# Batch 0 multiplied with the base layer while w2 is read, its low-rank part added later

### What is the reference?

```python
# x: (8, 1024, 512) float32, cond: (8, 512); RANK = 8, D = 512
ae = layernorm(cond) * ln_g + ln_b
h = gelu(ae @ w1 + b1)                      # (8, 512)
xw = h @ w2 + b2                            # (8, 2 * 512 * 8): w2 is 16 MB
x_a, x_b = split(xw, 2, axis=-1)            # each reshaped to (8, 512, 8)
layer = base_layer + einsum('bdr,bkr->bdk', x_a, x_b)   # one layer for each batch
y = x + einsum('btc,bco->bto', x, layer)
# then a feed-forward product in fp8, whose scale is the maximum of |y| over all batches
out = x + bf16(quant(y) @ quant(weight).T * scales + bias)
```

### What does the change do?

The base layer is read first, and x of batch 0 before w2. The base layer alone is split into high and low parts (into the buffers of the first layer), and batch 0 is multiplied with it: its first half ahead of the tiles of w2, its second half between them (x_base). When side a of the factors is known, batch 0's rows of it are turned by four products with the identity, and x is multiplied with them (u, 8 rows); when side b is known, u is multiplied with b_stack and added to y of batch 0 (correct, add_corr), one half before batch 1 and one in the middle of it. VectorE adds the base product onto x in place (add_first), since the identity is not yet in the base layer at that time. The maxima of batch 0 are taken in the last batch, and the weight of the second stage is read and scaled two batches later. w2's tiles lie in the buffers 1 to 6 and then 2 and 3 again; the loop of the x stage runs from batch 3. The eight products that only kept TensorE busy before batch 0 are left out, and the small inputs are issued by ScalarE.

```diff
+        a_turned = layer_lo[:, 0, :]
+        u_hi, u_lo = ((layer_lo[:, 1 + n, :], u_second[:, n, :]) for n in range(2))
...
-            return y[:, i, :, :].rearrange("p r (k n) -> p r k n", n=N)
+            return y[:, 1 + i if i < 6 else i - 4, :, :].rearrange("p r (k n) -> p r k n", n=N)
         def w2_source(w2, i):
...
         @block.sync
         def _(sp):
             sp.dma_start(cond_sb, cond).then_inc(cond_in, 16)
+            sp.dma_start(base_sb[:, :, :], base).then_inc(base_in, 16)
             sp.dma_start(w1_sb, w1).then_inc(w1_in, 16)
-            for dst, src in ((g_col[:, :], ln_g), (lb_col[:, :], ln_b),
-                             (b1_col[:, :], b1), (bias_col[:, :], bias)):
-                sp.dma_start(dst, src).then_inc(small_in, 16)
-            sp.dma_start(b2_sb[:, :, :], b2).then_inc(b2_in, 16)
+            sp.dma_start(y[:, 0, :, 0:N], x[0, :, :, 0:N]).then_inc(x_in[0], 16)
+            sp.dma_start(y[:, 0, :, N:T], x[0, :, :, N:T]).then_inc(second_half_in[0], 16)
             for i in range(TILES - 1):
+                if i >= 6:
+                    sp.wait_ge(w2_used, i - 4)
                 sp.dma_start(w2_tile(i), w2_source(w2, i)).then_inc(w2_in[i], 16)
-            sp.wait_ge(h_sum, 1)
+            sp.wait_ge(w2_used, TILES - 5)
             for k in range(2):
                 sp.dma_start(w2_tile(TILES - 1)[:, :, k, :], w2_source(w2, TILES - 1)[:, :, k, :])\
                     .then_inc(w2_in[TILES - 1 + k], 16)
             sp.wait_ge(w2_used, 1)
-            sp.dma_start(base_sb[:, :, :], base).then_inc(base_in, 16)
-            sp.dma_start(y[:, 0, :, 0:N], x[0, :, :, 0:N]).then_inc(x_in[0], 16)
-            sp.dma_start(y[:, 0, :, N:T], x[0, :, :, N:T]).then_inc(x0_in, 16)
+            sp.dma_start(y[:, 1, :, 0:N], x[1, :, :, 0:N]).then_inc(x_in[1], 16)
+            sp.dma_start(y[:, 1, :, N:T], x[1, :, :, N:T]).then_inc(second_half_in[1], 16)
             def load_x(b, par, before):
-                sp.wait_ge(w2_used, b + 1)
-                if before is not None:
-                    sp.wait_ge(x_in[par], before)
+                if b < 4:
+                    sp.wait_ge(w2_used, TILES - 1 if b == 2 else TILES + 1)
+                sp.wait_ge(x_in[par], before)
                 sp.dma_start(y[:, b, :, :], x[b]).then_inc(x_in[par], 16)
...
+            act.wait_ge(base_in, 16)
+            for g in range(2):
+                cols = slice(D // 2 * g, D // 2 * (g + 1))
+                act.activation(layer_hi[:, :, cols], base_sb[:, :, cols], ACT.Copy).then_inc(layer_hi_ready, 1)
+            def split_x_in_two(b, waits):
+                for ready, count in waits:
+                    act.wait_ge(ready, count)
+                for kg, signal in enumerate((first_k_hi[b], x_hi)):
+                    act.activation(part_hi[0][:, 2 * kg:2 * kg + 2, :], y[:, b, 2 * kg:2 * kg + 2, 0:N],
+                                   ACT.Copy).then_inc(signal, 1)
+            split_x_in_two(0, ((x_in[0], 16),))
...
+            split_x(0, 1, 0)
             keep_product(0)
             act.wait_ge(factor_mm, STACKS)
             act.activation(a_stack[:, :, :], ps[:, FACTOR_BANK[0]:FACTOR_BANK[0] + STACKS, :], ACT.Copy)\
                 .then_inc(stack_hi, 1)
-            split_x(0, 0, 0)
+            act.wait_ge(turn_mm, 1)
+            act.activation(a_turned, ps[:, TURN_BANK, :], ACT.Copy).then_inc(turned, 1)
+            for h in range(HALVES):
+                act.wait_ge(u_mm, h + 1)
+                act.activation(u_hi[h], ps[:, U_BANK + h, :], ACT.Copy).then_inc(u_hi_ready, 1)
             keep_product(1)
-            for s in range(STACKS):
-                act.wait_ge(factor_mm, STACKS + s + 1)
-                act.activation(b_stack[:, s, :], ps[:, FACTOR_BANK[1] + s, :], ACT.Copy).then_inc(stack_hi, 1)
+            act.wait_ge(factor_mm, STACKS + 1)
+            act.activation(b_stack[:, 0, :], ps[:, FACTOR_BANK[1], :], ACT.Copy).then_inc(stack_hi, 1)
+            split_x_in_two(1, ((x_in[1], 16), (y_mm, 2), (u_mm, 1)))
...
+            for g in range(2):
+                cols = slice(D // 2 * g, D // 2 * (g + 1))
+                dve.wait_ge(layer_hi_ready, g + 1)
+                dve.tensor_tensor(layer_lo[:, :, cols], base_sb[:, :, cols], layer_hi[:, :, cols].bitcast(f32),
+                                  ALU.subtract).then_inc(layer_lo_ready, 1)
+            def split_x(b, h):
+                dve.wait_ge(x_hi, 2 * b + h + 1)
+                dve.tensor_tensor(part_lo[h][:, :, :], y[:, b, :, N * h:N * (h + 1)],
+                                  part_hi[h][:, :, :].bitcast(f32), ALU.subtract).then_inc(x_lo, 1)
+            split_x(0, 0)
             dve.wait_ge(h_sum, 1)
             for q in range(COLS):
                 last = turn(h_sum_t, ps_h, q)
             last.then_inc(h_turned, 1)
-            def split_w2(i, j):
-                dve.wait_ge(w2_hi, 2 * i + j + 1)
-                dve.tensor_tensor(part_lo[i % 2][:, 2 * j:2 * j + 2, :], w2_half(SPLIT[i], j),
-                                  part_hi[i % 2][:, 2 * j:2 * j + 2, :].bitcast(f32), ALU.subtract).then_inc(w2_lo, 1)
+            split_x(0, 1)
...
+            def add_first(h, g, made, count, signal):
+                dve.wait_ge(made, count)
+                at = y[:, 0, 2 * g:2 * g + 2, N * h:N * (h + 1)]
+                dve.tensor_tensor(at, at, ps[:, 2 * g:2 * g + 2, :], ALU.add).then_inc(signal, 1)
+            def add_corr(h):
+                for g in range(2):
+                    dve.wait_ge(y_kept, 2 * h + g + 1)
+                    add_first(h, g, corr_mm, 2 * h + g + 1, corr_added)
...
             def batch(b, par, last=False):
+                if isinstance(b, int) and b == 1:
+                    add_corr(0)
                 if not last:
                     own_rows(b + 1)
                 split_x(b, 1)
-                if isinstance(b, int) and b == 0:
+                if isinstance(b, int) and b == 2:
                     weight_scale()
+                if last:
+                    for h in range(HALVES):
+                        for g in range(2):
+                            max_y(0, h, g)
                 for g in range(2):
                     max_y(b, 0, g)
+                if isinstance(b, int) and b == 1:
+                    add_corr(1)
...
+            for h in range(HALVES):
+                for g in range(2):
+                    dve.wait_ge(x_lo, h + 1)
+                    add_first(h, g, y_mm, 2 * h + g + 1, y_kept)
             dve.wait_ge(stack_hi, 1)
             for q in (1, 3):
                 last = stack_low(a_stack, slice(0, STACKS), slice(FACTOR_BANK[0], FACTOR_BANK[0] + STACKS),
                                  QUAD * q, QUAD)
             then(last)
             own_rows(0)
-            split_x(0, 0)
-            for s in range(STACKS):
-                dve.wait_ge(stack_hi, 1 + s + 1)
-                stack_low(b_stack, s, FACTOR_BANK[1] + s, 2 * QUAD, 2 * QUAD).then_inc(stack_lo, 1)
+            for h in range(HALVES):
+                dve.wait_ge(u_hi_ready, h + 1)
+                dve.tensor_tensor(u_lo[h], ps[:, U_BANK + h, :],
+                                  u_hi[h].bitcast(f32), ALU.subtract).then_inc(u_lo_ready, 1)
+            dve.wait_ge(turn_mm, 1)
+            own_rows(1)
+            dve.wait_ge(stack_hi, 2)
+            stack_low(b_stack, 0, FACTOR_BANK[1], 2 * QUAD, 2 * QUAD).then_inc(stack_lo, 1)
+            dve.wait_ge(first_k_hi[1], 1)
+            dve.tensor_tensor(part_lo[0][:, 0:2, :], y[:, 1, 0:2, 0:N], part_hi[0][:, 0:2, :].bitcast(f32),
+                              ALU.subtract)
             dve.wait_ge(base_ready, 1)
             dve.wait_ge(layer_mm, 1)
...
                 cols = slice(P * m, P * (m + 1))
                 dve.tensor_tensor(layer_sum[0][:, :, cols], sum_banks(4)[:, :, cols],
                                   base_sb[:, :, cols], ALU.add).then_inc(summed, 1)
-            for m, (hi, lo) in enumerate(((first_hi_ready, first_lo_ready), (layer_hi_ready, layer_lo_ready))):
+            dve.wait_ge(x_hi, 3)
+            dve.tensor_tensor(part_lo[0][:, 2:4, :], y[:, 1, 2:4, 0:N], part_hi[0][:, 2:4, :].bitcast(f32),
+                              ALU.subtract).then_inc(x_lo, 1)
+            dve.wait_ge(stack_hi, 3)
+            stack_low(b_stack, 1, FACTOR_BANK[1] + 1, 2 * QUAD, 2 * QUAD).then_inc(stack_lo, 1)
+            for m, (hi, count, lo) in enumerate(((first_hi_ready, 1, first_lo_ready),
+                                                 (layer_hi_ready, 3, layer_lo_ready))):
                 cols = slice(P * m, P * (m + 1))
-                dve.wait_ge(hi, 1)
+                dve.wait_ge(hi, count)
+                dve.wait_ge(corr_mm, 2)
                 dve.tensor_tensor(layer_lo[:, :, cols], layer_sum[0][:, :, cols], layer_hi[:, :, cols].bitcast(f32),
                                   ALU.subtract).then_inc(lo, 1)
-            sum_layer(0, 4, (1,))
-            split_layer(0, 1)
-            batch(0, 0)
```

(178 more changed lines are left out.)

15 lines of the change are left out of this document (8 added, 7 removed).

### What does the profiler show before the change?

How to read it: one execution, slowest core, us unless ns; L and a number is a source line. 1 busy time by engine, 2 the same in 40 slices (tenths; PEclk the granted TensorE clock), 3 DMA queues, 4 the chain that set the end, 5 groups by cost and what they waited for, 6 DMA issues and landing times.

```text
span 328.6 us, 3456 instructions
## 1 busy us (share of the span) xinstructions
PE 286.4 (87%) x1270; PEld 189.8 (58%) x1270; DVE 203.0 (62%) x212; ACT 154.6 (47%) x135; POOL 6.3 (2%) x23
## 2 busy tenths in 40 slices
PE   5783761999999999999999999999998699887793
PEld 1120110588888888888888888888873243333241
DVE  4100300786786738728737657477337999999994
ACT  3010102243545433532534345244007989999983
POOL 2300002000000000000000000000000000000000
PEclk9979976799999999999999999999997979999799
DMA  7999999999633000000000000002943699999578
GB/s 242 397 413 409 409 400 408 429 425 427 265 127 132 1 0 2 0 0 0 0 0 0 0 0 0 0 0 96 368 175 130 196 399 409 393 415 412 220 278 345
DMA packets 14490, 68.35 MB, mean 208 GB/s; under 512 B 1664, under 2 KB 1664, under 8 KB 11408
## 3 DMA queue, kind: packets, MB, share of 16 engines
q1 hardware_dynamic: 14480, 68.22, 52.8%
HBM read 51.44 MB, written 16.78 MB: 208 GB/s over the span
## 4 chain that ended last, share of the span: by engine, by line
PE 64%; DMA 12%; DVE 11%; issue 6%; SPq 4%; ACT 2%; DVEq 0%; ACTq 0%
PE ps L880 53%; DMA y<-in_w 8%; PE ps L917 6%; DMA y<-in_x 4%; DVE y_q L707 2%; PE ps L858 2%; DVE y L729 2%; SPq L250 2%; DVE resid_a L729 1%; DVE y_q L720 1%; SPq L242 1%; PE ps L809 1%; DVE y_q L761 1%; ACT scaled L449 1%; DVE y_q L715 1%
## 5 line engine op out<-in xcount | busy, mean ns | idle before, releaser
L880 PE MATMUL ps<-part_hi,layer_hi 128*128 128x512 f32 x256 | 99.8, 390 | 0.3 <-DVE layer_lo L664 0.3
L880 PE MATMUL ps<-part_lo,layer_hi 128*128 128x512 f32 x256 | 99.7, 389 | 0.0
L880 PE MATMUL ps<-part_hi,layer_lo 128*128 128x512 f32 x256 | 99.6, 389 | 0.0
L917 PE MATMUL ps<-y_q,w_q 128*128 128x512 bf16 x256 | 59.9, 396 | 10.4 <-DVE y_q L720 6.2
L601 DVE TENSOR_REDUCE tile_max<-y (+1 forms) x28 | 34.0, 1215 | 38.7 <-ACT y L387 38.7
L880 PEld LDWEIGHTS ps<-part_hi,layer_hi 128*128 128x128 f32 x256 | 48.1, 188 | 10.5 <-issue 0.7
L880 PEld LDWEIGHTS ps<-part_hi,layer_lo 128*128 128x128 f32 x256 | 48.1, 188 | 10.1
L880 PEld LDWEIGHTS ps<-part_lo,layer_hi 128*128 128x128 f32 x256 | 48.1, 188 | 9.6
L377 ACT ACTIVATE part_hi<-y 128x2048 fp32r (+1 forms) x16 | 30.6, 1914 | 47.5 <-PE ps L880 30.9
L917 PEld LDWEIGHTS ps<-y_q,w_q 128*128 128x128 bf16 x256 | 25.5, 102 | 45.0 <-issue 10.1
L562 DVE TENSOR_TENSOR part_lo<-y,part_hi 128x2048 fp32r<-128x2048 f32 x16 | 36.6, 2287 | 16.5 <-ACT part_hi L377 16.1
(11 more groups left out here) (90 smaller groups left out, 144.7 us busy)
## 6 DMA issues: line engine op xcount, KB each, us to landing
y<-in_w SPq DMA_DIRECT2D x7, 2048.0 KB, 22.7
y<-in_x SPq DMA_DIRECT2D x7, 2048.0 KB, 9.7
y<-in_x SPq DMA_DIRECT2D x10, 1024.0 KB, 9.1
out<-y SPq DMA_DIRECT2D x20, 512.0 KB, 3.8
y<-in_w SPq DMA_DIRECT2D x4, 1024.0 KB, 17.4
resid_a<-in_x SPq DMA_DIRECT2D x3, 1024.0 KB, 7.3
out<-resid_a SPq DMA_DIRECT2D x6, 512.0 KB, 6.3
resid_b<-in_x SPq DMA_DIRECT2D x2, 1024.0 KB, 6.2
```

Source lines behind the costliest of these rows:

```text
L880: last = pe.matmul(ps[:, first_bank + c, :], w_part, x_part[h][:, k, :], start=(k == 0 and w_part is w_hi and x_part is part_hi), stop=(k ...
L917: last = pe.matmul(ps[:, 2 * j + h, :], w_q[:, k, P * j:P * (j + 1)], y_q[par][:, k, N * h:N * (h + 1)], start=(k == 0), stop=(k == KC - 1))
```

### How long did it take before?

| what | before |
|---|---|
| time, median of 3 runs | 330.63 us (330.16 to 330.66) |
| time of the profiled execution | 330.34 us |
| its span | 328.6 us |
| TensorE (PE) busy | 286.4 us, 87% of the span |
| VectorE (DVE) busy | 203.0 us, 62% |
| ScalarE (ACT) busy | 154.6 us, 47% |
| moved by DMA | 68.35 MB, mean 208 GB/s |
| chain that ended last | PE 64%, DMA 12%, DVE 11%, issue 6%, SPq 4%, ACT 2% |

### What was predicted before the run?

The prediction took TensorE to bound the kernel from 64.62 us on, transfers before that. Sum: 330.6 - 22.7 + 2.7 + 1.9 + 1 = 313.5, say 314 us, 8 times in 10 between 309 and 320.

### What happened to the run time?

The changed kernel took 318.09 us (median of 4 runs, 315.36 to 319.53) against 330.64 us before (330.16 to 332.62): a ratio of 0.96, 95% interval 0.9524 to 0.9675, and 12.55 us less. The profiled execution took 319.53 us with a span of 317.8 us; it is the slowest of the four, so its trace is to be read with that in mind: the two profiled executions differ by 10.81 us (330.34 and 319.53), the medians by 12.55 us. The forecast was 314 us, 309 to 320.

The account below looks back on a forecast made before the run.

Parts of the forecast that it names:

- A whole batch leaves the path: In the x stage: batch 0's 96 products move into idle time of TensorE at the head, taking 22.74 us off the path.
- Batch 1 begins near 67.3 us: Ahead of the x stage: w2 queues behind 3 MB more, its last product ends near 58.4 us, batch 1 starts 2.7 us later.
- TensorE's sum ahead of batch 1: Before batch 1: batch 0 22 us, w2 about 16, low-rank and turning products about 8, from some 15 us; close to bound.
- From the end of w2 to batch 1: Last product copied, factors finished, first layer made and split: 7.9 us; first-half correction and second small VectorE round add about 1 us.
- The second correction costs 1.9 us: In the x stage: eight more products on TensorE for the second correction, about 1.9 us.
- 1 us of waits for VectorE: In the x stage: VectorE, busy 26.11 of 33.90 us, gets four more additions of 1.2 us; 1 us put for waits.
- The way to the slower side: Between w2 tiles: TensorE blocks at a low clock, batch 0 takes twice 22 us, kernel about 334 us; slower 0.05.
- The four maxima moved to the last batch fit: In the last batch: batch 0's four maxima fit where no next layer is made; no time added in the sum.

### Why the forecast held, and which of its terms was too small

The main cause of the measured outcome: batch 0's 96 products left the x stage, 22.74 us with the making of a layer, and stand where TensorE had been waiting for w2. TensorE was busy 7.89 of 13 us there before and all the time after. That the place makes the gain was shown by a run with the same products and reads in which batch 0 came after the first four tiles of w2: TensorE waited for the tiles again and the kernel took 332.13 us against 330.49 us before the change, the gain gone.

Only 12.55 of the 22.74 us remain. In the trace 7.84 us go to the stage ahead of the x stage: batch 1 begins at 72.46 us where batch 0 began at 64.62 us. The second correction takes 1.87 us and a low clock at the start of batch 1 takes 1.18 us. The stage ahead is now bound by TensorE's own work, which runs from 17.7 to 63.4 us without a wait, followed by 9.07 us in which the last factors and the first layer are made. Two runs show that it is TensorE and not the transfers: 0.79 MB more to read ahead of w2 moved the start of batch 1 by -0.1 us (317.95 us), and 16 products of batch 0 left out moved it by -3.83 us (315.33 us).

Point by point:

- *A whole batch leaves the path, 22.74 us.* Right: the later batches run as before, 21.79 + 0.95 us each.
- *Batch 1 begins near 67.3 us, 2.7 us later than batch 0 did, since w2, read 3 MB later, is used up near 58.4 us.* This step failed: the transfers were taken as what sets the end of w2, and the start came 7.84 us later. The end of w2 is nearly all of the miss: it came at 63.39 us, 5.0 us after the forecast's 58.4. The last tile of w2 had landed by 57.5 us, much as forecast, but TensorE came to it at 61.49 us. The forecast did work out TensorE's sum, 46 us from some 15 us on, and called it close to bound. Fifteen and 46 make 61 us, later than 58.4, so if that sum runs to the end of w2, as the measured one below does, TensorE should have been the term by the forecast's own numbers.
- *TensorE's sum ahead of batch 1: 46 us from some 15 us on.* The size was right for the stretch up to the end of w2, 45.7 us from 17.73 to 63.39 us. The start was 2.7 us late, a cost of the change that the forecast put at nothing. In the kernel before, the product with w1 ran from 8.32 to 14.84 us; with the change it waits until 11.64 us for the layer norm's small vectors, which now land at 10.60 us, and ends at 17.73. With two of the vectors read ahead of the base layer it began at 10.45 us, as w1 itself then came last, and batch 1 began 1.17 us earlier (314.62 us). Part of this stretch can be had back in another way: with TensorE kept busy up to that product it took 3.59 instead of 6.09 us at a granted clock of 1.00 instead of 0.50, batch 1 began 2.57 us earlier, and the kernel took 315.18 us. That low clock is no part of the miss, since the 15 us already held a product of 6.52 us. Before the change its length was free, as the transfers bound. Whether this product also explains the spread of the runs (315.36 to 319.53 us) is not shown: runs of two variants in which it stayed slow (5.83 and 5.75 us in their traces) lay within 1.2 and 1.7 us.
- *From the end of w2 to batch 1, 7.9 + 1 us.* The sum was right, 72.46 - 63.39 = 9.07 us, but by luck. The 7.9 us, taken from the kernel before, held 3.80 us of spreading the last factors, at a granted clock of 0.50 (1.2 GHz); the chain now holds 1.14 us of it, at 1.00. So the correction and the second round of small work on ScalarE and VectorE add some 3.8 us and not 1.
- *The second correction costs 1.9 us.* Right, 1.87 us.
- *1 us of waits for VectorE, which gets four more additions.* The size was right (1.18 us) and the reason wrong. The 1.18 us are the clock: TensorE was idle for 2.06 us just before, the granted clock was 0.50 (1.2 GHz) from 72 to 74 us and 0.83 on average up to 80 us, and eight products took 3.15 instead of 2.0 us. With the correction of the first half made twice to fill that idle time, the clock stayed at 1.00, batch 1's first 24 products took 5.46 instead of 6.62 us and the kernel 316.65 us. The change itself left out the eight products that had kept TensorE busy before the x stage, where the clock was 1.00.
- *The way to the slower side: TensorE blocks between the tiles at a low clock, batch 1 begins near 88 us.* It didn't come about: the granted clock is 0.96 to 1.00 from 16 to 64 us, and TensorE doesn't pause. The run with w2's tiles first came near these numbers (batch 1 at 86.58 us, 332.13 us), but by waits for the tiles: batch 0 took 11.40 + 11.15 us there and not twice 22.
- *The four maxima moved to the last batch fit.* Right: the lead is 11.88 us at batch 3's layer and 11.73 us at the last addition.

In the trace the difference to the forecast is thus in one place, the start of batch 1: 72.46 - 67.3 = 5.2 us. Of the median time it is 318.09 - 314 = 4.1 us, inside the stated range.

On the clock, the Trainium skill (TensorE: Matmul & The Clock Gate, section HAM oscillation) says that waits between bursts of products bring the array to its low clock, so that the next burst starts cold. The traces of the change agree in both places: 6.09 against 3.59 us, and 3.15 against 2.00 us. The kernel before does not bear it out at the first: its product with w1 took 6.52 us with a granted clock of 1.00 on record.

### What carries over to other kernels?

When work is moved into another engine's wait, the stage gets the longer of two sums: write both out to the end, from their real starts, and use the longer one in the forecast instead of noting that they are close. As soon as an engine becomes the bound of a stage, everything ahead of its first instruction costs time that was free before: here small transfers and a product at the low clock. Filler products in two idle stretches ahead of a dense run paid here, 2.5 and 1.2 us in the traces; look for such stretches again when a change moves the run.

### What did the runs show of the hardware that was not expected?

Of four vectors of 2 KB, issued by ScalarE on a queue of its own beside large reads, the last landed 3.3 us later than when all four were issued behind w1 on the queue of the large reads. The DMA issues of the kernel before, and after (tile, queue, count, KB, us from issue to landing):

```profile
g_col<-in_ln_g SPq DMA_DIRECT2D x1, 2.0 KB, 4.7
lb_col<-in_ln_b SPq DMA_DIRECT2D x1, 2.0 KB, 4.5
b_col<-in_b SPq DMA_DIRECT2D x1, 2.0 KB, 4.2
bias_col<-in_bias SPq DMA_DIRECT2D x1, 2.0 KB, 4.2
```

```profile
g_col<-in_ln_g ACTq DMA_DIRECT2D x1, 2.0 KB, 1.9
lb_col<-in_ln_b ACTq DMA_DIRECT2D x1, 2.0 KB, 5.2
b_col<-in_b ACTq DMA_DIRECT2D x1, 2.0 KB, 7.2
bias_col<-in_bias ACTq DMA_DIRECT2D x1, 2.0 KB, 8.4
```

Issued from 1.67 to 3.08 us before, they landed 0.2 to 0.5 us apart, from 6.4 to 7.3 us. Issued from 0.79 to 2.17 us after, while the base layer and w1 moved on the other queue, they landed at 2.7, 6.4, 8.9 and 10.6 us. The last of them holds back the layer norm. In the run with two of the vectors moved ahead of the base layer, the two left on ScalarE's queue were issued before the base layer's read, and they landed 1.9 and 1.8 us after their issue; so it is not that queue by itself that is slow. A queue of its own was no shortcut past large transfers here. The Trainium skill (DMA: Bandwidth & Descriptors, section Queues, rings and completion order) says that each DMA engine takes turns between queues packet by packet. By that, a transfer of many tiny packets would get one packet for each large one of the other queue. These landings, 1.7 to 3.7 us apart, agree with that, but no run here measured the turns themselves.
